# Identity products on TensorE before x arrives, and x loaded as two pairs of token tiles

## The chip, the cores and the metric

The kernel runs on the eight cores of one Trainium2 chip, each core with its own copy of the program and its own share of the tokens. The time of a run is the device time of the slowest core, in microseconds. Before the change it is 142.48 us, the median of three runs (142.28 to 142.95). The engines of a core are named as in the profile: PE is TensorE's matmul part and PEld its weight loads, DVE is VectorE, ACT is ScalarE, POOL is GpSimd, and SP is SyncE, which issues the DMAs.

## The reference

A transformer layer with layer norms ahead of its two halves. Shapes: x is 4 x 512 x 512 (f32), the attention has 32 heads of 16, the feed-forward part has 1376 inner columns and weights that are rounded to -1, 0 or 1 times a scale.

```python
def _layernorm(x, axis=-1, eps=1e-05):
    m = jnp.mean(x, axis=axis, keepdims=True)
    v = jnp.var(x, axis=axis, keepdims=True)
    return (x - m) / jnp.sqrt(v + eps)

x = x + attention(_layernorm(x), Wq, bq, Wk, bk, Wv, bv, Wo, bo)   # causal
x = x + ffn(_layernorm(x), w_gate, w_up, w_down)                   # ternary weights
```

## The kernel before, in words

Two cores share one batch of 512 tokens. Each computes keys and values of all 512 tokens and takes every second token as a query, 256 in all. The core's x is `xk`, 512 tokens of 512 columns; `xa` holds it as four tiles (`NT` = 4) of 128 tokens, a token on a partition.

The start, which the change touches, goes like this on each engine:

- SP issues the four loads of x, one tile each (L319 to L321), each with its own semaphore `x_loaded[tt]`. Behind them it issues the key and query weights of the first block (`wk0`, `wq0`), the columns, `wv`, `bv`, the rest of `wk` and `wq`, and the eight pieces of the gate and up weights (L328 to L336). Then it waits for all four transpositions (L337) and issues `wo`, whose tile `wo_sb` takes the place of `xa`, and the rest.
- POOL writes the constants: `ident`, the 128x128 identity in f32 (L361 to L364), then masks and ones. Then it computes the reciprocal root of the variance for each tile (L354 to L356).
- DVE goes through the tiles (L658 to L666): it waits for the load of tile tt, takes its statistics (L661), mean and variance (`moments`), and then normalises tile tt - 1 in place (L665), for which it waits for POOL's root.
- PE waits for `ident`, then transposes a normalised tile in four pieces of 128 columns into one PSUM bank (`x_transposed`, L734 to L738; banks 4 to 7 for the four tiles). After the third tile it multiplies the first half of the keys' first block (`keys(0, 0, c)`), transposes the fourth tile, does the second half of that block, and then the first block of the queries (`queries`, which waits for all four tiles in `xT`). What follows is an order written out by hand (`PE_ORDER`, `DVE_ORDER`, `ACT_ORDER`, `POOL_ORDER`), the same for every core.
- ACT copies each transposed tile from its bank to `xT` (L514), where the tokens stand as columns in their own order. The queries read every second column of `xT`, the keys halves of 256 columns, the values tiles of 128.

Each f32 product of 128 rows stands in the trace as two records; a transposition of a tile stands as four. PSUM bank 3 is first written by a value product of the long order.

Of the kernel before, what the change touches and what calls it, by code (L numbers as in the profile page):

```python
# [11 lines left out]
P = 128  # L12
# [3 lines left out]
LQ = L // SHARE  # L16
QT = LQ // P
NT = L // P
NC = D // P
# [26 lines left out]
HF = D // HALVES  # L46
PROBS = (2, 3)
XT_BANK = 4
ROUND = 1.5 * 2.0 ** 23

RAW = ([(0, c, 1, P, I) for c in range(NC)] + [(1, c, 1, P, I) for c in range(NC)]
# [94 lines left out]
def preln_block(nc, xk, cols, wk0, wq0, wk, wq, wv, bv, wo, bo, wg, wu, wd, out):  # L146
    ctx = ExitStack()
    with ctx:
        def sb(name, shape, dt, where=ctx):
            return where.enter_context(nc.sbuf_tensor(name, shape, dt))  # L150

        def sem(name):
            return ctx.enter_context(nc.semaphore(name))
# [3 lines left out]
        xT = sb("xT", [P, NC, L], F32)  # L157
# [16 lines left out]
        ident = sb("ident", [P, P], F32)  # L174
# [10 lines left out]
        def region(first, then):  # L185
            with ExitStack() as early:
                a = [sb(*x, early) for x in first]
            with ExitStack() as late:
                b = [sb(*x, late) for x in then]
            size = max(sum(4 * x.shape[1] * x.shape[2] for x in a), 0)  # L190
            return a, b, size

        def hold(name, nbytes):
# [13 lines left out]
        early_probs, late, n = region(  # L207
            [(f"probs0_{s}", [P, QH, HOME[0]], F32) for s in range(PROBS[0])],
            [("x2n", [P, QT, D], F32)] + [(f"{x}{s}", [P, 2, P], F32) for x in ("gate_s", "inter") for s in range(2)])
# [3 lines left out]

        ps = ctx.enter_context(nc.psum_tensor("ps", [P, 8, 512], F32))

        x_loaded = [sem(f"x_loaded{t}") for t in range(NT)]
        xr_loaded = sem("xr_loaded")
        cols_loaded = sem("cols_loaded")
        wk0_loaded = sem("wk0_loaded")
# [91 lines left out]
        def raw(n):  # L311
            m, c, k, rows, _ = RAW[n]
            return (wg_sb, wu_sb, wd_sb)[m][0:rows, c:c + k, :], (tg, tu, td)[m][0:rows, c:c + k, :]
# [2 lines left out]

        @block.sync
        def _(sp):
            x_t = xk.rearrange("(t p) d -> t p d", p=P)  # L319
            for tt in range(NT):  # L320
                sp.dma_start(xa[:, tt, :], x_t[tt]).then_inc(x_loaded[tt], 16)  # L321

            def load_raw(n):
                m, c, k, rows, _ = RAW[n]
                src = (wg, wu, wd)[m][P * c:P * (c + k - 1) + rows, :].rearrange("(k p) n -> p k n", p=rows)
                sp.dma_start(raw(n)[0], src).then_inc(raw_loaded[n], 16)

            sp.dma_start(wk0_sb[:], wk0).then_inc(wk0_loaded, 16)  # L328
            sp.dma_start(wq0_sb[:], wq0).then_inc(wq0_loaded, 16)
            sp.dma_start(columns[:], cols).then_inc(cols_loaded, 16)  # L330
            sp.dma_start(wv_sb[:], wv).then_inc(wv_loaded, 16)
            sp.dma_start(bv_sb[:], bv.partition_broadcast(P)).then_inc(bv_loaded, 16)
            for dst, src in ((wk_sb, wk), (wq_sb, wq)):
                sp.dma_start(dst[:], src).then_inc(wqk_loaded, 16)
            for n in range(GU_RAW):
                load_raw(n)  # L336
            sp.wait_ge(xT_ps, NT)  # L337
            sp.dma_start(wo_sb[:], wo.rearrange("(c p) n -> p c n", p=P)).then_inc(wo_loaded, 16)
            sp.dma_start(bo_sb[:], bo.partition_broadcast(P)).then_inc(bo_loaded, 16)
            own = xk.rearrange("(t p two) d -> two p t d", p=P, two=SHARE)[SHARE - 1]  # L340
            sp.dma_start(xr[:], own).then_inc(xr_loaded, 16)
            for n in range(GU_RAW, len(RAW)):
                load_raw(n)
            for k, (tt, at, n) in enumerate(OUTS):
                sp.wait_ge(y_ready, k + 1)
                sp.dma_start(out.rearrange("(t p) d -> t p d", p=P)[tt][:, at:at + n],
                             xr[:, tt, at:at + n]).then_inc(stored, 16)
            sp.wait_ge(stored, 16 * len(OUTS))

        @block.gpsimd  # L350
        def _(g):
# [6 lines left out]
            def constants():  # L358
                pool.memset(minus_half[:], -0.5).then_inc(half_ready, 1)
                pool.memset(minus_round[:], -ROUND).then_inc(half_ready, 1)  # L360
                pool.memset(ident[:], 0.0).then_inc(ident_ready, 1)  # L361
# [45 lines left out]
            def rounded(n, h):  # L407
# [3 lines left out]
                part = raw(n)[0].rearrange("p k n -> p (k n)")[:, I // 2 * h:I // 2 * (h + 1)]  # L411
                pool.tensor_scalar(part, part, winv[:, m:m + 1], ROUND, ALU.mult, ALU.add).then_inc(round_ready, 1)

            def rounded_down(n):
                g.wait_ge(thr_step, THR_STEPS[2])
                part = raw(n)[0]
                pool.tensor_scalar(part, part, winv[0:part.shape[0], 2:3], ROUND, ALU.mult, ALU.add).then_inc(round_down_ready, 1)

# [30 lines left out]
        def _(a):  # L449
            act = nc.scalar  # L450
# [60 lines left out]
            act.activation(scratch[:], minus_half[:], ACT.Exp).then_inc(table_loaded, 1)  # L511
            for n in range(NT):
                a.wait_ge(xT_ps, n + 1)
                act.activation(xT[:, :, P * n:P * n + P], ps[:, XT_BANK + n, :].rearrange("p (c t) -> p c t", c=NC),  # L514
                               ACT.Copy).then_inc(xT_ready, 1)
            a.wait_ge(cols_loaded, 16)
            for kind, *x in ACT_PLAN:
# [18 lines left out]
        def _(v):  # L536
            dve = nc.vector

            def moments(tt, scale):

                v.wait_ge(stats_ready, tt + 1)
                dve.bn_aggr(mv[:, tt, :], stats[:, tt, :]).then_inc(mv_ready, 1)
                v.wait_ge(mv_ready, tt + 1)
                dve.tensor_scalar(rstd[:, tt:tt + 1], mv[:, tt, 1:2], EPS, scale ** -2, ALU.add, ALU.mult).then_inc(var_ready, 1)
# [112 lines left out]

            for tt in range(NT + 1):  # L658
                if tt < NT:
                    v.wait_ge(x_loaded[tt], 16)  # L660
                    dve.bn_stats(stats[:, tt, :], xa[:, tt, :]).then_inc(stats_ready, 1)  # L661
                    moments(tt, 1.0)
                if tt:
                    v.wait_ge(rstd_ready, tt)
                    dve.tensor_scalar(xa[:, tt - 1, :], xa[:, tt - 1, :], mv[:, tt - 1, 0:1], rstd[:, tt - 1:tt],  # L665
                                      ALU.subtract, ALU.mult).then_inc(xn_ready, 1)  # L666
# [26 lines left out]
        def _(pe):  # L693
            mm = nc.tensor.matmul
# [32 lines left out]
            def open_bank(u, g=0):  # L727
                bank = BANKS[u][g]
                at = USERS[bank].index((u, g))
                if at:  # L730
                    released(*USERS[bank][at - 1])
                return bank

            def x_transposed(n):  # L734
                pe.wait_ge(xn_ready, n + 1)
                for c in range(NC):
                    i = nc.tensor.transpose(ps[:, XT_BANK + n, P * c:P * c + P], xa[:, n, P * c:P * c + P], ident[:])  # L737
                i.then_inc(xT_ps, 1)  # L738
# [134 lines left out]
                    "wsum": weight_sums, "wo": output_projection, "x2": x2_transposed, "gu": gate_up, "dn": down}  # L873
            pe.wait_ge(ident_ready, 2)
            for n in range(NT - 1):
                x_transposed(n)
            for c in range(NC // 2):
                keys(0, 0, c)
# [60 lines left out]
```

## Time and profile before

| | us |
|---|---|
| median of the runs | 142.48 (142.28 to 142.95) |
| the profiled execution, its own time | 143.7 |
| its span on the slowest core, core 5 | 141.3 |
| spans of the other seven cores | 138.2 to 139.3 |
| PE busy in the span | 125.8 (89%) |
| ACT / DVE / POOL busy | 80.2 / 79.2 / 57.3 |

The profile is of one execution and shows its slowest core. The span runs from the core's first instruction to its last; 2.4 us of the execution's own time lie around it. The engines are busy side by side, so the shares don't add up to one. The page also has the span in 40 slices of 3.5 us, with the busy share of each engine in tenths and the TensorE clock that was granted.

### The profile page before, as it was taken

The page shows a single profiled execution, that of the slowest core. Times are in us where ns is not written, and L with a number is a line of the kernel's source. Part 1 is how long each engine was busy: PE and PEld are TensorE (multiplying, and loading weights), DVE is VectorE, ACT ScalarE, POOL GpSimd, SP SyncE. Part 2 cuts the span into 40 slices and gives each one's busy share as a digit, 9 for nine tenths or more (in the row PEclk, how much of TensorE's full clock was granted, in tenths as well). Part 3 has the DMA queues.
Part 4 walks back from the last instruction along what each step waited for, and adds up shares of the span by engine and source line. Part 5 has one row for each costly group of instructions (what it writes and reads, how often), then busy time and mean ns, then how long its engine had stood idle before and what let it go on. Part 6 is the DMA issues. An engine that isn't in the chain of part 4 may idle for free.

```text
span 141.3 us, 3952 instructions; the slowest of 8 cores (138.2 to 141.3 us)
## 1 busy us (share of the span) xinstructions
PE 125.8 (89%) x1536; PEld 93.4 (66%) x1536; DVE 79.2 (56%) x257; ACT 80.2 (57%) x138; POOL 57.3 (41%) x115
## 2 busy tenths in 40 slices
PE   0179997999999999959879997999999999999992
PEld 0148874576777685736455554879978766599981
DVE  0880235753455986759982996796276265432221
ACT  4033202089899998689876878726957603224320
POOL 7540000320099969563795016315564321203320
PEclk9999998999999999999977999999999999999999
DMA  4999999999999930000000000000000000010002
GB/s 117 202 306 294 357 327 344 284 285 312 321 269 306 343 125 2 5 0 0 5 2 0 5 0 0 5 0 5 5 5 0 5 0 0 5 74 5 2 0 74
DMA packets 5601, 15.52 MB, mean 110 GB/s; under 512 B 624, under 2 KB 880, under 8 KB 5456
## 3 DMA queue, kind: packets, MB, share of 16 engines
q1 hardware_dynamic: 5584, 15.28, 35.2%
q8 instruction: 12, 0.20, 0.6%
q14 instruction: 5, 0.04, 0.1%
HBM read 14.76 MB, written 0.52 MB: 108 GB/s over the span
## 4 chain that ended last, share of the span: by engine, by line
PE 82%; DVE 8%; issue 4%; DMA 3%; ACT 1%; SPq 1%; DVEq 0%
PE ps L854 14%; PE ps L764 13%; PE ps L775 10%; PE ps L788 10%; PE ps L803 8%; PE ps L867 7%; PE ps L816 7%; PE ps L751 5%; PE ps L833 4%; DMA xa<-in_xk 3%; DVE ps L563 3%; PE ps L795 1%; PE ps L737 1%; DVE stats L661 1%; PE ps L841 1%
## 5 line engine op out<-in xcount | busy, mean ns | idle before, releaser
L563 DVE CUSTOM_DVE_ANT_0 ps<-ps,future 128x256 f32<-128x256 f32 (+1 forms) x64 | 33.8, 590 | 14.2 <-PE ps L788 14.2
L464 ACT ACTIVATE probs<-ps 128x384 f32<-128x384 f32 (+1 forms) x32 | 20.9, 702 | 13.6 <-PE ps L803 13.5
L397 POOL TENSOR_SCALAR_AFFINE_SELECT probs<-probs 128x128 f32<-128x128 f32 (+1 forms) x48 | 15.2, 339 | 27.8 <-ACT probs L464 27.6
L764 PE MATMUL ps<-xT,wk_sb 128*128 128x256 f32 x64 | 20.9, 443 | 0.0
L775 PE MATMUL ps<-wv_sb,xT 128*128 128x256 f32 x64 | 18.4, 399 | 0.0
L803 PEld LDWEIGHTS ps<-q_sb,k_sb 32*128 32x128 f32 x384 | 12.5, 186 | 7.2 <-issue 5.6
L788 PE MATMUL ps<-k_sb,q_sb 32*128 32x256 f32 (+1 forms) x128 | 15.2, 544 | 1.9 <-DVE mx L563 0.7
L803 PE MATMUL ps<-q_sb,k_sb 32*128 32x128 f32 (+1 forms) x384 | 14.3, 277 | 2.7 <-issue 1.0
L764 PEld LDWEIGHTS ps<-xT,wk_sb 128*128 128x128 f32 x64 | 12.7, 217 | 4.7 <-issue 2.8
L775 PEld LDWEIGHTS ps<-wv_sb,xT 128*128 128x128 f32 x64 | 11.4, 193 | 3.7 <-issue 1.9
L423 POOL TENSOR_TENSOR il<-inter,ih 128x256 f16<-128x256 f32 (+1 forms) x12 | 7.5, 629 | 15.2 <-ACT ih L508 15.2
L456 ACT ACTIVATE k_sb<-ps,columns 128x256 f32<-128x256 f32 x16 | 8.2, 563 | 9.1 <-PE ps L764 9.1
L816 PEld LDWEIGHTS ps<-probs,v_aug 128*32 128x32 f32 x384 | 9.8, 111 | 4.3 <-issue 2.8
L816 PE MATMUL ps<-probs,v_aug 128*32 128x128 f32 (+1 forms) x384 | 11.8, 263 | 0.6 <-DVE mx L563 0.4
L854 PE MATMUL ps<-x2h,tg 128*128 128x128 f16 (+1 forms) x88 | 12.2, 219 | 0.0
L854 PE MATMUL ps<-x2h,tu 128*128 128x128 f16 (+1 forms) x88 | 12.2, 219 | 0.0
L854 PE MATMUL ps<-x2l,tu 128*128 128x128 f16 (+1 forms) x88 | 12.2, 219 | 0.0
L854 PE MATMUL ps<-x2l,tg 128*128 128x128 f16 (+1 forms) x88 | 12.2, 219 | 0.0
L503 ACT ACTIVATE gate_s<-ps 128x256 f32<-128x256 f32 (+1 forms) x12 | 4.4, 366 | 13.0 <-PE ps L854 12.7
L737 PE MATMUL ps<-ident,xa 128*128 128x128 f32 x16 | 4.4, 429 | 7.5 <-DVE xa L665 7.5
L648 DVE TENSOR_TENSOR inter<-ps,gate_s 128x256 f32<-128x256 f32 (+1 forms) x12 | 4.8, 401 | 11.0 <-ACT gate_s L503 11.0
L788 PEld LDWEIGHTS ps<-k_sb,q_sb 32*128 32x128 f32 x128 | 5.4, 192 | 7.0 <-issue 6.7
(80 smaller groups left out, 241.8 us busy)
## 6 DMA issues: line engine op xcount, KB each, us to landing
wg_sb<-in_wg SPq DMA_DIRECT2D x4, 688.0 KB, 17.2
wu_sb<-in_wu SPq DMA_DIRECT2D x4, 688.0 KB, 25.0
wd_sb<-in_wd SPq DMA_DIRECT2D x5, 512.0 KB, 16.3
xa<-in_xk SPq DMA_DIRECT2D x4, 256.0 KB, 4.2
wv_sb<-in_wv SPq DMA_DIRECT2D x1, 1024.0 KB, 9.3
wo_sb<-in_wo SPq DMA_DIRECT2D x1, 1024.0 KB, 27.2
wk_sb<-in_wk SPq DMA_DIRECT2D x1, 768.0 KB, 11.8
wq_sb<-in_wq SPq DMA_DIRECT2D x1, 768.0 KB, 13.3
```

The costliest lines, as they stand in the source:

```text
L397: pool.affine_select(out=part, in_=part, compare_op=ALU.is_ge, fill=0.0, base=SHARE - 1, pattern=[[0, part.shape[1]], [SHARE, DIAG]], chan ...
L423: pool.tensor_tensor(il[0:m, n:n + k, part], inter[u % 2][0:m, 0:k, :], ih[0:m, n:n + k, part], ALU.subtract).then_inc(il_ready, 1)
L456: act.activation(k_sb[:, 2 * blk + e, part], unit_bank(("kK"[half], blk))[:, 0:LQ], ACT.Identity, bias=col(f"k{e}{blk}"), scale=col(rows)) ...
L464: act.activation(probs[qt][t % PROBS[qt]][:, 2 * n:2 * n + 2, 0:SCOLS[qt]], ps[:, bank:bank + 2, 0:SCOLS[qt]], ACT.Exp, scale=HD ** -0.5). ...
L563: dve.tensor_tensor_reduce(out=part, in0=part, in1=future[:, lo:L], scale=1.0, scalar=NEG, op0=ALU.add, op1=ALU.max, accum_out=mx[e][:, qt ...
L764: i = mm(unit_bank(("kK"[half], n))[:, 0:LQ], qk_weight(wk0_sb, wk_sb, n, c), xT[:, c, LQ * half:LQ * half + LQ], start=(c == 0), stop=(c ...
L775: i = mm(unit_bank(("vV"[late], n))[:, 0:HF], xT[:, c, at:at + P], wv_sb[:, c, HF * half:HF * (half + 1)], start=(c == 0), stop=(c == NC - 1))
L788: i = mm(ps[:, banks[g], 0:cols], q_sb[rows, t, queries_of(qt)], k_sb[rows, t, 0:cols], start=True, stop=True, tile_position=(32 * g, 0))
L803: i = mm(ps[:, banks[g], at:at + cols], k_sb[rows, t, P * kb:P * kb + P], q_sb[rows, t, P * qt + lo:P * qt + P], start=True, stop=True, ti ...
L816: i = mm(ps[32 * h:32 * h + 32, bank, lo:P], v_aug[:, kb, QH * blk + h, HD * e:HD * e + 2 * HD], probs[qt][t % PROBS[qt]][:, h, at:at + cols],
L854: i = mm(ps[0:m, bank, P * j:P * j + P], w[:, c, rows], x[:, c, queries_of(tt)], start=(c == 0 and x is x2h), stop=(c == NC - 1 and x is x2l))
L867: i = mm(unit_bank(u)[:, 0:cols], part[0:m, c, queries_of(tt)], td[0:m, c, at:at + cols], start=(c == 0 and part is ih), stop=(c == NI - 1 ...
```

## The change

Thirteen f32 products of the identity with itself are put ahead of the first transposition, three ahead of the second and three ahead of the third. They write PSUM bank 3, which nobody reads before another product starts it anew. x is loaded in two loads in place of four: each takes 256 tokens, two neighbouring tokens on one partition (4 KB in a piece), so that tile 2h holds the even tokens of half h and tile 2h + 1 the odd ones. A tile's statistics wait for the load of its half. ACT puts the transposed tile back in token order: it writes every second column of `xT`.

```diff
+FIRST_FILL = (13, 3, 3)
+FILL_BANK = 3
...
-        x_loaded = [sem(f"x_loaded{t}") for t in range(NT)]
+        x_loaded = [sem(f"x_loaded{half}") for half in range(2)]
...
-            x_t = xk.rearrange("(t p) d -> t p d", p=P)
-            for tt in range(NT):
-                sp.dma_start(xa[:, tt, :], x_t[tt]).then_inc(x_loaded[tt], 16)
+
+            x_half = xk.rearrange("(h p two) d -> h p two d", p=P, two=2)
+            for half in range(2):
+                sp.dma_start(xa[:, 2 * half:2 * half + 2, :], x_half[half]).then_inc(x_loaded[half], 16)
...
-                act.activation(xT[:, :, P * n:P * n + P], ps[:, XT_BANK + n, :].rearrange("p (c t) -> p c t", c=NC),
+                half, odd = divmod(n, 2)
+                act.activation(xT[:, :, LQ * half + odd:LQ * half + LQ:2], ps[:, XT_BANK + n, :].rearrange("p (c t) -> p c t", c=NC),
                                ACT.Copy).then_inc(xT_ready, 1)
...
-                    v.wait_ge(x_loaded[tt], 16)
+                    v.wait_ge(x_loaded[tt // 2], 16)
...
+            def keep_busy(n):
+
+                for _ in range(n):
+                    mm(ps[:, FILL_BANK, 0:P], ident[:], ident[:], start=True, stop=True)
+
...
             for n in range(NT - 1):
+                keep_busy(FIRST_FILL[n])
                 x_transposed(n)
```

## Rows read from the trace of the kernel before

**Rows 1.** The page: PE's busy tenths and granted clock by slice; longest chain's shares.
```profile
PE   0179997999999999959879997999999999999992
...
PEclk9999998999999999999977999999999999999999
...
PE 82%; DVE 8%; issue 4%; DMA 3%; ACT 1%; SPq 1%; DVEq 0%
```

**Rows 2.** Waits, core 5: engine, tile, line <- releaser: total us, times, longest.
```profile
PE ps L737 <- DVE xa L665: 7.5, 3, 6.5
...
DVE stats L661 <- DMA xa<-in_xk: 4.0, 2, 3.8
```

**Rows 3.** Timeline, core 5, from 0 us: start, duration, engine, line, operation.
```profile
1.29 0.29 POOL L363 TENSOR_SCALAR_AFFINE_SELECT ident<-ident 128x128 f32<-128x128 f32 x1 [0.24 <-POOL ident L361]
...
3.75 0.70 DVE L661 BATCH_NORM_STATS2 stats<-xa 128x6 f32<-128x512 f32 x1 [3.75 <-DMA xa<-in_xk]
...
5.77 0.54 DVE L665 TENSOR_SCALAR xa<-xa,mv,rstd 128x512 f32<-128x512 f32 x1
...
6.59 0.69 DVE L661 BATCH_NORM_STATS2 stats<-xa 128x6 f32<-128x512 f32 x1 [0.28 <-DMA xa<-in_xk]
...
8.20 1.12 PE L737 MATMUL ps<-ident,xa 128*128 128x128 f32 x4 [0.65 <-DVE xa L665]
...
10.04 0.55 DVE L665 TENSOR_SCALAR xa<-xa,mv,rstd 128x512 f32<-128x512 f32 x1 [0.44 <-POOL rstd L356]
```

**Rows 4.** Chain in order of time, core 5: start, us, what.
```profile
1.70 4.87 DMA xa<-in_xk
...
9.66 1.11 PE ps L737 x4
10.77 1.71 PE ps L764 x4
12.48 0.85 PE ps L737 x4
...
14.89 1.81 PE ps L751 x8
```

**Rows 5.** Timeline of core 0 from 12 us.
```profile
12.23 0.60 PE L737 MATMUL ps<-ident,xa 128*128 128x128 f32 x4
...
12.87 0.60 ACT L514 ACTIVATE xT<-ps 128x512 f32<-128x512 f32 x1 [1.50 <-PE ps L737]
...
13.61 1.60 PE L751 MATMUL ps<-xT,wq_sb 128*128 128x256 f32 x6
```

**Rows 6.** Queries (L751): core 5 from the timeline, core 2 (first start to last).
```profile
14.73 1.52 PE L751 MATMUL ps<-xT,wq_sb 128*128 128x256 f32 x6
...
L751 PE MATMUL ps<-xT,wq_sb x32: 385/388/492, 14.5 to 54.5; 128*128 128x256 f32 x32
```

**Rows 7.** Spans and mean granted clock of two cores.
```profile
core 0: 138.2 us, clock 1.000
...
core 5: 141.3 us, clock 0.980
```

**Rows 8.** Windows, core 5: length; busy PE, PEld, DVE, ACT, POOL; PEclk; DMA; GB/s.
```profile
20.00:25.00 5.00, 4.26 (x28) 2.66 (x20) 2.93 (x14) 1.02 (x2) 0.00 (x0) 0.82 0.97 339
...
72.60:76.10 3.50, 3.48 (x29) 2.47 (x29) 1.52 (x5) 3.37 (x6) 3.39 (x6) 0.51 0.00 0
```

**Rows 9.** The four loads of x (L321), core 5, from issue to landing.
```profile
DMA to landing us min/median/max: 2.9/4.2/5.3
```

**Rows 10.** Gate weights, core 5: loads, first reader, issue to landing.
```profile
L326 SPq DMA_DIRECT2D wg_sb<-in_wg x4: 478/624/668, 6.3 to 8.2; - x4
L480 ACT ACTIVATE junk<-wg_sb x4: 1344/1347/1353, 29.3 to 36.5; 128x1376 f16<-128x1376 f32 x4
...
DMA to landing us min/median/max: 14.9/17.2/19.4
```

**Rows 11.** Windows of core 5 early in the load of x, same columns.
```profile
4.20:4.90 0.70, 0.00 (x0) 0.00 (x0) 0.63 (x4) 0.00 (x0) 0.00 (x0) 1.00 0.28 9
```

## Prediction

> **What bounds the kernel now.** I began with the page and the spans of the cores. The whole is a TensorE chain: the chain that ended last is 82% PE [rows 1], and the only stretch where PE has nothing to do for long is the start, 6.5 us until the first transpose [rows 2]. The waits name two links there: DVE waits for the DMA of x, and PE waits for DVE's normalised tiles. Next I read the start in order of time on core 5, the slowest [rows 3]. x arrives in four loads; DVE takes statistics of a tile (0.7 us), then its mean and variance, and normalises the tile before it (third statistics at 6.59, fourth tile normalised at 10.04 + 0.55 = 10.6). So from the third statistics to the fourth normalised tile there are 4.0 us, set by DVE and POOL, whatever PE does. PE transposes a tile when it is normalised.
>
> Then the chain in order of time [rows 4]. From 9.66 on it is PE that is late, not DVE: third transposition 1.11, four records of key products 1.71 (0.43 each), fourth transposition 0.85 (0.21 each); the eight query records after 14.7 take only 1.81 (0.23 each). A record of 128x256 costs 0.43 us before and 0.23 after. That is the slow level of TensorE's clock, 1.2 GHz, against 2.4, though the granted clock on the page reads 9 or 1.00 from the start [rows 1]; ahead of the fast pace lie idle time, transposes with gaps, and unbroken work with the key products in it. On core 0 the fourth transposition already runs at the fast pace, and its queries begin at 13.61, against 14.7 on core 5 and 14.5 on core 2 [rows 5, 6]. The spans follow: 138.2 on core 0, 141.3 on core 5 [rows 7]. Of core 5's surplus some 1.7 us is another thing, a stretch of 3.5 us at a granted clock of 0.51 after sparse work (half of 3.5) [rows 8].
>
> **The change, part by part.** (1) Thirteen identity products, as soon as ident is there. POOL ends it at 1.29 + 0.29 = 1.6 us [rows 3]. A product of f32 128x128 by 128 columns is two records of half the columns of a key record: two times 0.21 = 0.43 us at the slow level, 0.21 at the fast one (from 0.43 and 0.23 for 256 columns [rows 4]). All slow they last 5.5 us, to 7.1; with seven slow and six fast, 7 x 0.43 + 6 x 0.21 = 4.3 us, to 5.9. The first normalised tile is there at 5.77 + 0.54 = 6.3 now [rows 3] and, by (3), at about 7.2: so they are hidden, also if none runs fast. Without that cover they would cost up to 0.8 us for the first transposition, and nothing behind it, as DVE is a tile behind anyway.
>
> (2) Three products before the second and three before the third transposition: 3 x 0.21 = 0.64 us fast, 1.3 slow. They lie in the wait for DVE: the second and third transpositions start at 8.20 and 9.66, 1.5 us apart and set by DVE [rows 3, 4], and a fast transposition takes half of 0.85, 0.43. Room for 0.64, not quite for 1.3 with a slow transposition of 0.85 (then up to 0.6 late, once). Price 0, bounds 0 and 0.6.
>
> (3) x in two loads of 512 KB instead of four of 256. Bytes and order are the same; a partition takes 4 KB in a piece. What was loaded alone is now waited for in pairs: the first statistics wait for what was the second load, the third for what was the fourth. The four landings of now [rows 9]: 2.9 us after issue for the first, 5.3 for the last, issued at about 2.2, so 7.5; the third 4.87 after 1.70 [rows 4], 6.6; median 4.2, so the second is 2 x 4.2 - 4.9 = 3.5 after an issue at 1.2, so 4.7. The first half is thus at 4.7 and not 3.7, and the second at 7.5, not 6.6, if the transfers run as now; two issues fewer (0.4 each) and fewer first packets may give back 0.1 to 0.4. DVE's chain: from first statistics to third 6.59 - 3.75 = 2.84, or 2.6 with no wait in it. So the third statistics start at max(4.7 + 2.6, 7.5) = 7.5: 0.9 later. Bounds: 0.2 later (first half 4.2, second no obstacle) and 1.4 (second half at 8.0). What else stands on SP's queue (first key and query weights, columns, wv, wk, wq, wg) is issued 0.85 us earlier; it helps nobody: the gate weights are issued from 6.3 to 8.2, land at the latest 19.4 us later, at 27.6, and are first read at 29.3 [rows 10], and no load but x is in the list of waits.
>
> The transfer of x has a gap: from 4.2 to 4.9 us the core moved 9 GB/s [rows 11]. That gap stands between the second and the third load. The Trainium skill ("DMA: Bandwidth & Descriptors", Specifications) gives a core about 358 GB/s from HBM; an estimate by that figure alone is 2.9 us for the 1 MB of x, and by it both halves would be there before DVE asks for them. The trace doesn't agree for x as a whole, since the last load lands at 7.5; that result is rival B.
>
> (4) ACT writes xT to every second token. Its copy takes 0.60 us from PSUM to neighbouring tokens [rows 5]; no row shows a strided write of ACT. The query products read every second token at 0.23 a record, its fast pace [rows 4], the nearest row: price 0, bounds 0 and 0.6 (twice the time, once on the path).
>
> (5) The gain: third transposition and first keys at the fast level. On core 5, in time from the third statistics: third transposition starts 3.07 later; now transposition and four key records take 1.11 + 1.71 = 2.8 and then the fourth transposition starts; fast they take 0.43 + 4 x 0.22 (half of 0.43) + 0.1 of filling = 1.4. So it starts at 7.5 + 3.07 + 1.4 = 12.0 (the tile is normalised at 7.5 + 4.0 = 11.5, so PE is still the later one). From a fast fourth transposition to the queries are 13.61 - 12.23 = 1.38 us (ACT's copy in it) [rows 5]. Queries at 13.35, against 14.73: 1.4 us earlier on core 5, 0.9 lost and 2.3 won. Core 2: 14.5, so 1.1. Core 0: 13.61, so 0.2. After that the order is unchanged, DVE, ACT and PE move together, and no load is near its use, so the shift reaches the end.
>
> The sum for the profiled execution is 143.7 (span 141.3 and 2.4 around it) - 1.4 = 142.3, but it lies 1.2 above the median of the runs, 142.48, with the stretch at 0.51 in it. The median run ends with some core whose clock came late or was lowered later. I take 1.0 for it, between cores 2 and 5 on one side and the 0.2 of core 0 on the other: 141.5.
>
> **The rivals.** (A) As above, 141.5, own range 140.9 to 142.2. Chance 0.50.
>
> (B) The gap in the transfer doesn't come with larger pieces, or comes behind x. Then the third statistics wait for DVE alone: first half at 4.2 to 4.5, third statistics at 6.9, queries at 12.8, 0.6 better than A: 140.9. For it: the gap falls where the second load is through and the third hasn't landed [rows 4, 9], and larger pieces may need less. Against: the bytes are the same and so is their order, and a gap that comes by the time since the start comes again. 0.17.
>
> (C) The identity products don't raise the clock, or it is raised only with the keys as now. The twelve transposes ahead of the keys left it low [rows 3, 4], so not every use of PE counts. Beside it, the Trainium skill ("TensorE: Matmul & The Clock Gate", Part 4: PE-mode transpose) states that transposes don't count as busy in the same way; the trace agrees, with 0.21 us a transpose still in the fourth tile. Plain products are what preceded the rise now. If they fail here, all that is left is the load: 0.9 us later, 142.48 + 0.9 = 143.4. 0.08.
>
> (D) The clock rises and falls again in the wait for the second half. Between the last of the thirteen and the first key PE would have transposes and six products, with gaps. For it: core 5 was granted 0.51 from 72.6 on, after slices of the page in which PE was busy 5 to 8 tenths [rows 1, 8]. Against: that was one stretch of a whole execution. It decides if the fall comes before the fourth transposition: keys, transposes and queries at half pace give back 2.3 us and a part of the queries' 0.9, and the later load stays: 143.4 or more. 0.12.
>
> (E) The gain is eaten: a strided copy of 0.3 to 0.6, the second half at 8.0, or a stage like the one at 0.82 of the clock from 20 to 25 us, longer or earlier with the added work (5 x 0.18 = 0.9 us [rows 8]): 142.3. 0.13.
>
> **How the numbers follow.** Half a per cent, about what a measurement of this kernel can tell from no change, is 0.7 us: the bounds are 141.8 and 143.2. Faster: 0.37 of A's 0.50, B's 0.17, 0.01 of E: 0.55. Same: 0.13 of A, 0.11 of E, 0.03 of C and D: 0.27. Slower: 0.18. The range reaches from B (140.9 and its bound 0.6 lower) to C and D: 140.3 to 143.4.
>
> **What would show it.** Products from 1.7 us at 0.43 apart, 0.21 apart before 7 us on every core; third statistics at about 7.5 with a wait for the DMA; key records at 0.22 to 0.23 from the first; fourth transposition at 12.0, queries at 13.4 on all eight cores within 0.5; ACT's copy still 0.60. Wrong if key records stay at 0.43 (C, D), if the third statistics start at 6.9 (B) or past 8, or if the queries are early and the end isn't: then something behind, a load or an 0.82 stage, took it.

## The result, and the profile after

| | before | after |
|---|---|---|
| median of the runs beside each other (us) | 142.63 (20 runs) | 141.95 (20 runs, 141.04 to 143.48) |
| profiled execution, its own time | 143.7 | 141.97 |
| its span on the slowest core | 141.3 (core 5) | 140.2 (core 7) |
| spans of the other seven cores | 138.2 to 139.3 | 136.9 to 138.3 |

The ratio of after to before is 0.9937, with an interval of 0.9916 to 0.9959: faster by 0.6%. The ratios here and below leave out runs in which one die was disturbed as a whole, and many runs with half-clock stretches fall out with them (6 of the 20 here, and of the experiments below 7 of 12 in e1 and none in e2 and e5), so a ratio can look better than the medians of all runs, which stand beside it.

The page of the kernel after, slowest core: the span, PE's busy tenths and the granted clock by slice, the instruction queue, the shares of the longest chain.

```profile
span 140.2 us, 4025 instructions; the slowest of 8 cores (136.9 to 140.2 us)
...
PE   5969997999999999869879997999999999999992
...
PEclk9999999999999999999977999999999999999999
...
q8 instruction: 13, 0.21, 0.7%
...
PE 80%; DVE 10%; DMA 4%; issue 3%; ACT 1%; DVEq 0%
```

PE is now busy from the first slice on, where [rows 1] have 0 and 1. The chain still has 80% PE, and DVE's share rose from 8 to 10%: at the start the chain now goes through DVE for longer. The two slices at 7 of the clock, 70 to 77 us, are there as before.

The spans and mean granted clocks of after, three of its eight cores:

```profile
core 0: 138.3 us, clock 1.000
...
core 6: 136.9 us, clock 1.000
core 7: 140.2 us, clock 0.987
```

The start on core 7 in order of time, the view of [rows 3]:

```profile
1.63 5.63 PE L741 MATMUL ps<-ident 128*128 128x128 f32 x26 [1.63 <-POOL ident L366]
...
5.80 0.70 DVE L665 BATCH_NORM_STATS2 stats<-xa 128x6 f32<-128x512 f32 x1 [5.80 <-DMA xa<-in_xk]
...
8.28 0.69 DVE L665 BATCH_NORM_STATS2 stats<-xa 128x6 f32<-128x512 f32 x1
...
11.34 0.66 PE L746 MATMUL ps<-ident,xa 128*128 128x128 f32 x4
11.83 1.03 PE L773 MATMUL ps<-xT,wk_sb 128*128 128x256 f32 x4
12.70 0.60 PE L746 MATMUL ps<-ident,xa 128*128 128x128 f32 x4
...
13.33 0.63 ACT L518 ACTIVATE xT<-ps 128x512 f32<-128x512 f32 x1 [0.66 <-PE ps L746]
...
14.11 2.05 PE L760 MATMUL ps<-xT,wq_sb 128*128 128x256 f32 x8
```

The 13 identity products are 26 records, from 1.63 to 7.26 (on the eight cores they take 4.5 to 5.9 us, as the clock rises sooner or later among them). The third transposition takes 0.66 where [rows 4] have 1.11, and four key records 0.87 from start to next start (11.83 to 12.70) where [rows 4] have 1.71. But the first statistics start at 5.80 and not at 3.75 as in [rows 3], and the third at 8.28, with no wait in brackets: DVE is late from its first tile on, and the second half of x is not waited for.

The same view of core 6, the neighbour of core 7:

```profile
4.09 0.69 DVE L665 BATCH_NORM_STATS2 stats<-xa 128x6 f32<-128x512 f32 x1 [4.09 <-DMA xa<-in_xk]
...
6.56 0.69 DVE L665 BATCH_NORM_STATS2 stats<-xa 128x6 f32<-128x512 f32 x1
...
7.34 0.66 PE L746 MATMUL ps<-ident,xa 128*128 128x128 f32 x4
...
12.39 1.82 PE L760 MATMUL ps<-xT,wq_sb 128*128 128x256 f32 x7
```

Core 6 is 1.7 us ahead with its first and third statistics and with its queries. Over the eight cores, 0 to 7, the first half of x lands at 5.29, 4.38, 5.33, 4.26, 5.38, 4.59, 4.06 and 5.78 us: in each pair of neighbours (0 and 1, 2 and 3, ...) one is early and one late. The queries follow it: 13.79, 12.81, 13.66, 12.71, 13.71, 12.92, 12.39 and 14.11.

Windows of cores 0 and 1 during the load, with the columns of [rows 8], the last of them GB/s. Core 0 first:

```profile
1.70:2.60 0.90, 0.90 (x4) 0.90 (x5) 0.00 (x0) 0.57 (x2) 0.90 (x4) 1.00 0.40 46
2.60:4.30 1.70, 1.70 (x10) 1.70 (x9) 0.00 (x0) 0.00 (x0) 1.40 (x4) 1.00 0.85 311
4.30:5.30 1.00, 1.00 (x7) 1.00 (x6) 0.00 (x0) 0.00 (x0) 0.00 (x0) 1.00 1.52 352
```

and core 1:

```profile
1.70:2.60 0.90, 0.90 (x4) 0.90 (x5) 0.00 (x0) 0.57 (x2) 0.90 (x4) 1.00 0.84 209
2.60:4.30 1.70, 1.70 (x10) 1.70 (x9) 0.00 (x0) 0.00 (x0) 1.40 (x4) 1.00 0.98 381
4.30:5.30 1.00, 1.00 (x10) 1.00 (x9) 0.86 (x2) 0.00 (x0) 0.00 (x0) 1.00 1.26 193
```

From 2.6 to 4.3 us the two cores move 311 + 381 = 692 GB/s, and in the first 0.9 us core 1 moved 209 and core 0 only 46. So core 1 has its half 0.9 us sooner. PE runs ten records on core 1 from 4.3 to 5.3 and seven on core 0: core 1 has the fast pace already for a part of it, while the granted clock reads 1.00 for both. The gap of [rows 11] is no longer there in this last window (352 and 193 GB/s, where cores 0 and 1 of the kernel before moved 64 and 59). It comes later, between the two halves; core 0 and then core 1:

```profile
5.40:6.10 0.70, 0.70 (x6) 0.70 (x5) 0.67 (x2) 0.00 (x0) 0.00 (x0) 1.00 0.99 44
5.70:6.40 0.70, 0.54 (x5) 0.35 (x4) 0.63 (x3) 0.00 (x0) 0.45 (x1) 1.00 0.36 18
```

All eight cores have a half microsecond at 53 GB/s or less, starting from 5.1 to 5.8 us here and from 4.3 to 4.7 us before. DVE is at work on the first half meanwhile and doesn't feel it.

The Trainium skill ("Trainium Architecture — The Big Picture", What's actually on the chip) has two neighbouring cores on one HBM stack, and its page "DMA: Bandwidth & Descriptors" (Specifications) has 716 GB/s for the stack, half of it for each. The trace agrees with the sum, 692 for the pair, and with the pairs of neighbours; that the stack is where the late core loses its time is argued from this, not shown.

Which core of a pair is late isn't chance either. In the eight profiled runs with loads of 512 KB or two queues, the late core of each of the 32 pairs is the one whose first instruction has a time stamp of 12.0 to 12.6 us in the raw trace (the times shown here are counted from that instruction); its neighbour's stamp is 25 us to 6.7 ms. What the stamps count from isn't shown. In the kernel before, cores 4 and 5 have a stretch at a granted clock of 0.81 from 19.98 and from 19.78 us, and cores 6 and 7 from 37.17 and from 37.38. If such a stretch is one event for a pair, the cores with the stamp of 12 us, 5 and 6, start 0.2 us behind their neighbours (an estimate). Whether the later start is what makes a core late wasn't tried.

Now the end. The slowest core, 7, is not the slowest for its start alone. Windows around its half-clock stretch:

```profile
69.00:71.68 2.68, 1.64 (x29) 0.73 (x25) 2.33 (x6) 1.92 (x3) 2.68 (x3) 1.00 0.00 0
71.68:75.10 3.42, 3.42 (x25) 2.34 (x24) 1.31 (x5) 3.40 (x6) 3.18 (x6) 0.50 0.01 2
75.10:79.00 3.90, 3.90 (x38) 2.26 (x34) 2.91 (x10) 2.00 (x4) 0.00 (x0) 1.00 0.01 4
```

PE was busy for 1.64 of 2.68 us, then fully for 3.42 us at 0.50 of the clock: half of that, 1.7 us, is lost in it. It is the stretch of [rows 8]. The runs whose spans were taken give its weight (one run of 162 us before and one of 161 us after are left out). "Lowered" are cores with a mean clock under 0.995. By the mean clock (0.98 or less) 31 of the 65 after had two such stretches or more, and three of the 82 before. A core with one stretch takes 1.4 (after) to 1.6 us (before) longer than one that isn't lowered.

| | before | after |
|---|---|---|
| runs | 86 | 31 |
| mean span of the cores not lowered (us) | 139.0 | 138.0 |
| cores lowered | 82 of 688 | 65 of 248 |
| runs whose slowest core was lowered | 49 of 86 | 26 of 31 |
| mean span of the slowest core (us) | 140.4 | 140.3 |
| the run's time less that span (us) | 2.5 (1.8 to 3.1) | 1.8 (1.8 to 2.0) |

A core gains 1.0 us, as forecast. The slowest core of a run gains 0.1, less than the uncertainty of its mean after (0.2 us). What the time gained, 0.7 us, lies outside of the spans.

### The profile page after: what moved, and what is told of

Read it like the earlier page. It is cut to its first block, busy times and chain, and to the rows that moved or that the text cites. A ratio compares the mean times of both kernels' runs of the same rounds, so it can differ in the third digit from the quotient of the medians.

```text
span 140.2 us, 4025 instructions; the slowest of 8 cores (136.9 to 140.2 us)
## 1 busy us (share of the span) xinstructions
PE 129.0 (92%) x1574; PEld 97.3 (69%) x1574; DVE 79.0 (56%) x257; ACT 80.4 (57%) x138; POOL 57.3 (41%) x115
## 4 chain that ended last, share of the span: by engine, by line
PE 80%; DVE 10%; DMA 4%; issue 3%; ACT 1%; DVEq 0%
PE ps L863 14%; PE ps L773 12%; PE ps L784 10%; PE ps L797 10%; PE ps L812 8%; PE ps L876 7%; PE ps L825 7%; PE ps L760 5%; PE ps L842 4%; DMA xa<-in_xk 4%; DVE ps L567 3%; DVE stats L665 2%; PE ps L804 1%; DVE xa L669 1%; PE ps L746 1%
## 5 line engine op out<-in xcount | busy, mean ns | idle before, releaser
L773 PE MATMUL ps<-xT,wk_sb 128*128 128x256 f32 x64 | 19.1, 412 | 0.0
L812 PEld LDWEIGHTS ps<-q_sb,k_sb 32*128 32x128 f32 x384 | 12.5, 186 | 7.2 <-issue 5.6
L773 PEld LDWEIGHTS ps<-xT,wk_sb 128*128 128x128 f32 x64 | 11.6, 198 | 4.4 <-issue 2.7
L760 PE MATMUL ps<-xT,wq_sb 128*128 128x256 f32 x32 | 9.4, 393 | 0.0
```

The source lines that it names most:

```text
L760: i = mm(unit_bank(("q", n))[:, 0:LQ], qk_weight(wq0_sb, wq_sb, n, c), xT[:, c, SHARE - 1::SHARE], start=(c == 0), stop=(c == NC - 1))
L773: i = mm(unit_bank(("kK"[half], n))[:, 0:LQ], qk_weight(wk0_sb, wk_sb, n, c), xT[:, c, LQ * half:LQ * half + LQ], start=(c == 0), stop=(c ...
L812: i = mm(ps[:, banks[g], at:at + cols], k_sb[rows, t, P * kb:P * kb + P], q_sb[rows, t, P * qt + lo:P * qt + P], start=True, stop=True, ti ...
```

## The experiments

**Each part alone.** First the products without the paired loads:

```diff
-            x_half = xk.rearrange("(h p two) d -> h p two d", p=P, two=2)
-            for half in range(2):
-                sp.dma_start(xa[:, 2 * half:2 * half + 2, :], x_half[half]).then_inc(x_loaded[half], 16)
+            x_t = xk.rearrange("(t p) d -> t p d", p=P)
+            for tt in range(NT):
+                sp.dma_start(xa[:, tt, :], x_t[tt]).then_inc(x_loaded[tt], 16)
```

(the copy to `xT` and the waits are those of before again).

> The products alone, with the four loads of x and the order of tokens of the kernel before. Theory 1 (products win, pairing the loads costs): the third statistics start at 6.2 to 7.0 as before, key records run at 0.21 to 0.23 us from the first, the queries start 5.8 us after the third statistics, at 12.1 to 12.8 on all cores against 13.8 to 14.1 on the cores with a late first half in the changed kernel; time 141.0, 0.9 less than the changed kernel. Rival (the two loads are needed for the gain, or a load of its own per tile leaves PE too long without plain work and its clock falls again): queries not before 13.3 or key records at 0.43, time 141.9 or more.

Median 141.59 of 12 runs (139.38 to 142.24; 141.0 was expected) against 142.65 of before, ratio 0.9842 (0.9788 to 0.9897). The cores that are not lowered take 137.25, 1.7 less than before's 138.96. The timeline of core 1:

```profile
3.77 0.69 DVE L664 BATCH_NORM_STATS2 stats<-xa 128x6 f32<-128x512 f32 x1 [3.77 <-DMA xa<-in_xk]
...
6.71 0.69 DVE L664 BATCH_NORM_STATS2 stats<-xa 128x6 f32<-128x512 f32 x1 [0.38 <-DMA xa<-in_xk]
...
10.28 1.03 PE L772 MATMUL ps<-xT,wk_sb 128*128 128x256 f32 x4
...
12.52 1.82 PE L759 MATMUL ps<-xT,wq_sb 128*128 128x256 f32 x7
```

The statistics start where those of [rows 3] do, within 0.12 us, and the queries start at 12.52, against 14.73 and 13.61 in [rows 6] and [rows 5]. The queries of all cores start from 12.1 to 12.8. So the products do the work, and e1 is better than the change under study: 0.9 us on the mean span of the slowest core (139.4), 0.4 on the median.

Then the paired loads without the products:

```diff
             for n in range(NT - 1):
-                keep_busy(FIRST_FILL[n])
                 x_transposed(n)
```

> The two loads alone, without any identity product. Theory 1: third statistics at 7.0 to 8.3 as in the changed kernel, key records at 0.43 us until the clock rises, queries at 14.5 to 16.2; time 143.3 to 143.8, slower than before by 0.8 to 1.1. Rival (the larger pieces bring the weights or x sooner and pay for themselves): third statistics not later than before by more than 0.3, time 142.6 or less.

143.69 (143.16 to 144.84), ratio 1.0091 (1.0053 to 1.0129): slower. The cores not lowered take 139.64, 0.7 more than before. Core 5 of it, an early one:

```profile
9.79 1.11 PE L746 MATMUL ps<-ident,xa 128*128 128x128 f32 x4 [0.34 <-DVE xa L669]
10.70 1.91 PE L773 MATMUL ps<-xT,wk_sb 128*128 128x256 f32 x4
...
14.00 2.05 PE L760 MATMUL ps<-xT,wq_sb 128*128 128x256 f32 x8
```

The transposition and the keys have the slow pace of [rows 4] again. On the cores not lowered the parts add up: -1.7 and +0.7 make the -1.0 of the table above.

**Is it the pairing on a partition, or the size of a load?** Two loads, each of two of the old tiles, in pieces of 2 KB; ACT's copy is again to neighbouring tokens.

```diff
-            x_half = xk.rearrange("(h p two) d -> h p two d", p=P, two=2)
+            x_half = xk.rearrange("(h t p) d -> h p t d", p=P, t=2)
```

> The changed kernel with two loads and the products, but a load takes two tiles of 128 neighbouring tokens each, in pieces of 2 KB, and ACT copies to neighbouring columns. If it is the piece of 4 KB that makes the first half land at 5.3 to 5.8 us on one core of a pair (0, 2, 4, 7) and at 4.1 to 4.6 on the other, it lands here at 4.2 to 5.0 on all, as the second load of the kernel before, and the time is 141.3. If it is the waiting for 512 KB by one semaphore, whatever the pieces, the landings and the time are those of the changed kernel, 141.9.

143.78 (142.28 to 144.92), ratio 1.0024 (0.9975 to 1.0072). The first halves land, core 0 to 7, at 5.49, 4.14, 4.13, 6.48, 4.21, 6.33, 4.26 and 6.88: again one of each two is late, and the late ones by 0.2 to 1.1 us more than with pieces of 4 KB. A packet of 4 KB takes 159 ns in the median and one of 2 KB 84. So it isn't the pairing on a partition that costs but the load of 512 KB, and in these two profiled runs the long pieces make it less bad. The cores not lowered take 138.1, like after's 138.0; 38 of 96 are lowered here, and the median lies 1.8 above that of after: neither of the two expected times came. In the profiled run one of the lowered is core 7, whose first half is there at 6.88 only and whose clock falls at 9.15, while PE waits for DVE. The copies to every second token cost next to nothing: 0.63 to 0.65 us against 0.60.

**Do only plain products raise the clock?** Each product replaced by two transposes of the identity, which makes the same number of records.

```diff
-                for _ in range(n):
-                    mm(ps[:, FILL_BANK, 0:P], ident[:], ident[:], start=True, stop=True)
+                for _ in range(2 * n):
+                    nc.tensor.transpose(ps[:, FILL_BANK, 0:P], ident[:], ident[:])
```

> The changed kernel with each identity product replaced by two transposes of ident, which take the same time at either level of the clock (26, 6 and 6). If only plain products raise TensorE's clock, the fill stays at 0.21 us a record to about 7.2 us, transposes of x and the first key records run at half pace (0.43), queries start at 15 to 16, time 143.4. If any work raises it: as the changed kernel, records at 0.11 before 7.5 us, queries at 13.0 to 14.1, 141.9.

142.50 (140.32 to 143.78), ratio 0.9944 (0.9894 to 0.9993), and 137.98 us on the cores not lowered, the same as after. Core 0:

```profile
1.64 5.26 PE L741 MATMUL ps<-ident 128*128 128x128 f32 x26 [1.64 <-POOL ident L366]
...
11.12 1.03 PE L773 MATMUL ps<-xT,wk_sb 128*128 128x256 f32 x4
```

The keys are at the fast pace, on all eight cores. Transposes in an unbroken row raise the clock like products. The twelve of the kernel before left it low; they came with gaps. That the gaps are the reason isn't shown: in e7 below the six products are 12 records without a gap, and on seven of eight cores the clock stays low behind them too. The Trainium skill ("TensorE: Matmul & The Clock Gate", Part 4: PE-mode transpose) has it that they don't count as busy the same way; this run doesn't bear that out for f32 transposes.

**How many products, and where?** Six ahead of the first transposition in place of thirteen, on e1:

```diff
-FIRST_FILL = (13, 3, 3)
+FIRST_FILL = (6, 3, 3)
```

> Four loads, six products ahead of the first transposition in place of thirteen (to 4.2 us, not 7.2), then 3 and 3. Theory: the clock rises only on cores where it would be raised while the six run; on others key records are still at 0.43 us at 10 us and queries start past 13. If the number isn't needed: rise before 7.5 us on all cores and queries at 12.1 to 12.8 as with thirteen.

142.66 (two runs). Products end at 4.56 and PE then waits 1.74 us. A window of core 0:

```profile
8.00:14.80 6.80, 6.01 (x23) 5.47 (x24) 2.64 (x8) 1.36 (x3) 1.56 (x2) 0.50 0.95 296
```

The clock had risen at 4.6 and fell again at 8.0; the queries start at 15.47. On the other cores it rises between 9 and 10.7 us only, in time for the keys, and their queries start from 12.4 to 13.6, on three of them earlier than the 13 that was expected. Next, all thirteen, but none between the transpositions, on the kernel after:

```diff
-FIRST_FILL = (13, 3, 3)
+FIRST_FILL = (13, 0, 0)
```

> The changed kernel without the three and three products between the transpositions. Theory: they are hidden and not needed where the clock has risen late, but on cores where it rose early (4.5 us) the wait for the second half makes it fall again before the keys: at least one core shows a stretch at 0.5 between 8 and 14 us and queries 1.5 later. If they aren't needed at all: no such stretch on any core, queries 5.8 us after the third statistics on all.

142.2 (two runs). From 9.6 to 13.0 us, core 0 first:

```profile
9.60:13.00 3.40, 2.97 (x11) 2.38 (x11) 1.75 (x5) 1.26 (x2) 0.99 (x2) 0.50 0.89 268
```

and core 5:

```profile
9.60:13.00 3.40, 2.61 (x16) 2.22 (x16) 1.24 (x4) 1.89 (x3) 0.78 (x1) 1.00 0.91 227
```

Four of the eight cores (0, 1, 3 and 4) have such a stretch, 11 records in the place of 16, and queries from 14.7 to 15.6; the other four have them from 12.5 to 13.6. This is rival D, and the three and three products keep it away on all cores in both profiled runs of the kernel after (not on all in e3, e6 and e9). The expectation tied the fall to an early rise, which isn't so: core 5, the first to rise (4.7 us), kept its clock, and core 1, which rose at 7.1, lost it.

**Can the gain be had at the end too?** Ten more products in the sparse stretch ahead of the half-clock ones, on e1. They write a bank that the next unit of PE's order starts anew, and they wait for that bank as the unit itself would (`keep_busy` takes the bank as a second argument). `MID_FILL` names the unit, and gives the bank's index and the number of products.

```diff
+MID_FILL = {("max", 0, 6): (3, 3), ("score", 0, 5): (0, 2), ("max", 1, 2): (1, 1), ("score", 0, 7): (2, 4)}
...
             for kind, *x in PE_PLAN:
+                if (kind, *x) in MID_FILL:
+                    g, n = MID_FILL[(kind, *x)]
+                    keep_busy(n, open_bank((kind, *x), g))
```

> Four loads as before and the 13, 3, 3 products, with ten more identity products where PE waits between 58 and 71 us (3 ahead of the maxima of quad 6, 2 ahead of the scores of quad 5, 1 ahead of the last tile's maxima of quad 2, 4 ahead of the scores of quad 7), each into a bank that has been released. Theory: the stretches of 3.4 us at half the clock that start between 60.8 and 72.7 us set the slowest core of most runs and cost 1.7 us each; with the waits filled they become rarer or vanish, all cores show a mean granted clock of 0.998 or more, time 139.5 to 140.2 against 141.6 of the products alone. Rival: a stretch comes from something else than what PE does there (a limit of the chip), then as many cores as before show 0.987 or 0.975 and the time is that of the products alone plus up to 0.3.

139.71 (139.18 to 140.03, six runs) against 142.90, ratio 0.9767 (0.9732 to 0.9802). The slowest core of the profiled run, its page:

```profile
span 137.8 us, 4067 instructions; the slowest of 8 cores (136.9 to 137.8 us)
...
PEclk9999999999999999999999999999999999999999
```

and in order of time and by windows, core 2:

```profile
67.10 0.38 PE L741 MATMUL ps<-ident 128*128 128x128 f32 x2
68.74 1.16 PE L741 MATMUL ps<-ident 128*128 128x128 f32 x8
```

```profile
66.00:69.00 3.00, 2.81 (x26) 1.31 (x19) 2.62 (x8) 2.73 (x4) 2.86 (x5) 1.00 0.00 0
69.00:72.00 3.00, 2.96 (x44) 2.47 (x44) 2.68 (x8) 2.23 (x6) 3.00 (x4) 1.00 0.01 3
72.00:76.00 4.00, 4.00 (x35) 2.41 (x34) 2.72 (x8) 3.53 (x5) 1.86 (x5) 1.00 0.02 4
```

The clock stays at 1.00 where [rows 8] have 0.51. Not one of the 48 cores of the six runs is lowered, and their mean span is 137.35: the ten products cost 0.1 us (137.25 in e1). The slowest core now takes 137.8 in the mean, 1.6 less than in e1 and 2.6 less than before. The repeat, in another set of runs:

> The four loads with 13, 3, 3 and the ten products of e5_mid, to repeat it: 139.7, no core below 0.995 in any run. If the first result was luck: some cores at 0.987 and a time over 140.5 in a third of the runs or more.

139.80 (139.65 to 140.21, six runs) against 142.91, ratio 0.9814 (0.9774 to 0.9853), again none of 48 cores lowered. This beats both kernels. The same ten on the kernel after:

> The changed kernel (two loads) with the same ten products between 58 and 71 us. Theory: as there, the half-clock stretches vanish and the rest is the load: 0.6 to 0.9 us above e5_mid, 140.3 to 141.0. Rival: no fewer stretches, 141.9 or more.

141.04 (140.74 to 142.07), ratio 0.9872 (0.9828 to 0.9916). Cores not lowered 138.15, 0.8 above e5: the price of the paired loads once more. The stretches in the middle are gone, but in two of the six runs the slowest core has one; in the profiled run it is core 7, at 8.6 to 12.0 us. Its first half of x had landed at 5.96 only. A late half makes PE's wait for DVE longer (2.1 us here, 6.48 to 8.59), and the clock can fall in it even with the three and three. It needn't: cores 3 and 5 of e3 wait for 2.9 and 2.8 us there and keep it.

**Can the loads be made quicker?** e5 with the second and fourth tile issued by ACT, so that two queues run side by side:

```diff
-            for tt in range(NT):
+            for tt in (0, 2):
                 sp.dma_start(xa[:, tt, :], x_t[tt]).then_inc(x_loaded[tt], 16)
...
+            for tt in (1, 3):
+                act.dma_start(xa[:, tt, :], x_t[tt]).then_inc(x_loaded[tt], 16)
```

> e5_mid with the second and fourth load of x issued by ACT, ahead of its table load, and the first and third by SP. If the issue on SP (0.42 us each) holds the loads back, the third tile lands 0.4 earlier, at 6.2 to 6.5, the queries start at 12.0 to 12.3 and the time is 139.3. If it is the gap in the transfer at 4.2 to 5.2 us, the third landing stays at 6.5 to 7.0 and the time at 139.7.

142.62 (141.1 to 143.38, and one run of 161.1), ratio 0.9961 (0.9922 to 1.0001): 2.9 us worse than e5, and neither of the expected times. DVE's first statistics on core 0:

```profile
4.02 0.69 DVE L668 BATCH_NORM_STATS2 stats<-xa 128x6 f32<-128x512 f32 x1 [4.02 <-DMA xa<-in_xk]
```

and on core 1:

```profile
6.47 0.69 DVE L668 BATCH_NORM_STATS2 stats<-xa 128x6 f32<-128x512 f32 x1 [6.47 <-DMA xa<-in_xk]
```

Cores 1, 2, 4 and 7 get their first tile at 5.6 to 6.5, their neighbours at 4.0. With one queue and loads of 256 KB the eight cores of the profiled run of e5 have it at 3.3 to 4.2. In these runs, the more a core asks for at once, the longer its neighbour waits for its first tile. The ten products are in this kernel too, and yet 23 of 88 cores are lowered (the run of 161.1 left out); in the profiled run it is core 7, from 8.46 us, again in the wait at the start.

**Controls.** The kernel before once more under a name of its own:

> The kernel before, once more beside the others, for the mean granted clock of each of its cores in every run. Theory: one core in seven or so shows 0.987 to 0.988 (one stretch of 3.4 us at half the clock) and a few 0.975 (two), and the slowest core of a run is nearly always one of them; time 142.7. If the stretches came only with the added products, no core is below 0.995 except by a stage at 0.81.

142.74 against 142.91, ratio 1.0022 (0.9986 to 1.0059): a difference of 0.4% can't be told from none. Sixteen of its 96 cores are lowered, one in six, and the slowest core in 8 of 12 runs. And the kernel after once more:

> The changed kernel once more: 141.9, about as many cores at 0.987 or 0.975 as in the kernel before (the change does nothing at 58 to 72 us); the cores at 1.000 end at 137 to 138.5, 1 less than such cores of the kernel before.

142.47 (140.24 to 143.53, and one run of 161.04) against 142.91, ratio 0.9878 (0.9826 to 0.993). The medians differ by 0.3%, less than in the first set (0.5%), the ratio by more; both say faster. Here the first halves land at 4.06, 5.78, 6.05, 4.17, 5.25, 4.35, 5.45 and 4.72: one of each two again, though not always the same one. As many lowered cores as in the kernel before were expected; they are 18 of 88 (the run of 161.04 left out) against 27 of 232.

**What lies outside of the span.** The DMA queues of core 0 of the kernel before, in a window from 139 to 142 us, after its last instruction at 138.2; kind, packets, MB, share:

```profile
q8 instruction: 1, 0.02, 2.1%
q14 instruction: 1, 0.01, 0.9%
```

and core 0 of the kernel after, from 138.4 to 142, its last instruction at 138.3:

```profile
q14 instruction: 1, 0.01, 0.7%
```

In the kernel before (all eight cores, six of eight in its control run) and in e2 (seven of eight) one more block of 16 KB of instructions is fetched, from about 1.9 us after the end of the span, and takes 0.9 to 1.4 us. In no profiled core of any kernel with the products is it there; they have 13 packets on that queue inside the span in the place of 12. The time outside of the span goes with it: 2.5 us in the mean before and 2.6 in e2, against 1.83 to 1.86 in every kernel with products. The Trainium skill ("Runtime: NRT & Kernel Launch", Instruction fetch mechanics) has an engine's instructions fetched in blocks of 16 KB, 256 instructions; the trace agrees on the size. Some 75 more instructions (3952 to 4025) would move the place of the block bounds, so that the last one falls into the span; that is the likely reason, and not shown. The control of the kernel before fits: the slowest core of its profiled run, core 7, is one of the two without the fetch, and 2.06 us of that run lie outside of the span. That this fetch is what the time waits for wasn't tried: a kernel with as many instructions that do nothing for the clock would tell.

## Why the prediction was right, and where it was wrong

141.5 was predicted and 141.95 measured; 0.98 us less than before were forecast and 0.68 came. The sum is near by luck: one of its terms failed, and another that was held constant stood in for it.

**(1) The thirteen products** held. They end between 6.2 and 7.6 us (to 5.9 or 7.1 were forecast), and the clock reaches its fast level between 4.5 and 7.5 us on all cores. On core 6 they made the first transposition late (7.34, the tile was normalised at 6.65), and with the three behind it the second too (8.51 for 8.11), which the step had ruled out; the third is on time again (9.62 for 9.57).

**(2) The three and three products** held as to the price, 0 at the third transposition and within its bound of 0.6 at the second (0.4 late on core 6): on core 7 the second transposition starts when its tile is there. What the step left out is what they are for: without them the clock falls on four of eight cores (e8).

**(3) The loads** came out with the right mean and the wrong picture. Third statistics were put at 7.5 on every core; they start at 6.56 to 8.28, 7.43 in the mean. The step took landings from one core of before and added them up; the trace of after shows two kinds of cores, first halves at 4.1 to 4.6 and at 5.3 to 5.8, and DVE's 2.5 us after the first half decide, not the second half, which makes it wait for 0.2 us at most (core 0). The loss measured by itself is 0.7 us (e2, and e1 beside after), forecast 0.9. By the estimate from the figure of the Trainium skill ("DMA: Bandwidth & Descriptors", Specifications) both halves would have been there before DVE asks. The first half wasn't on any core; the time went in the slow start (46 and 209 GB/s up to 2.6 us on cores 0 and 1) and, for the second half, in the gap.

**(4) ACT's copy**: 0.63 for 0.60. Price 0 held.

**(5) The gain** held to a tenth from the third statistics on. Key records at 0.22; from third statistics to fourth transposition 12.70 - 8.28 = 4.42 (forecast 12.0 - 7.5 = 4.5); from there to the queries 1.41 (1.38). Queries at 13.26 in the mean (13.35), but over 1.7 us and not within 0.5 on each side. The 2.3 us won were those of core 5, the latest of the trace of before; over all cores not lowered the products win 1.7 (e1). The shift reached the end of such cores: 1.0 us (1.7 less 0.7), the 1.0 of the forecast.

**The step that failed** is the last one, from the shift of a core to the time: "The median run ends with some core whose clock came late or was lowered later. I take 1.0 for it". The sentence names the right cores and then gives them the gain of the others. A core that is lowered later decides 26 of 31 runs after and 49 of 86 before, and cores are lowered more often, and twice, after the change. The slowest core's mean span went from 140.4 to 140.3. The forecast had this in its last sentence ("if the queries are early and the end isn't: then something behind, a load or an 0.82 stage, took it"), but it was neither of these two, and no rival had it as its mechanism. It also took the 2.4 us around the span as constant, and they fell by 0.7. That term was no part of the reasoning, and without it the kernel after would have been in the middle of "same".

**The rivals.** B came true in half: on all cores the third statistics wait for DVE, as it said, and on four they start at 6.56 to 7.08 (6.9 said); the other four are later than A. Its reason failed: the gap is still there, a microsecond later and between the halves. C's premise fell with e4: transposes count, so the slow transposes of the kernel before were no sign that they don't. D didn't happen in the profiled run of after, but it is real in e8, e7, e3, e6 and e9, on one core or more of each, and by its mechanism: a fall of the clock in or behind a wait for DVE, then half pace through transpositions and, in e7 and e8, keys; on every core with such a fall the clock is up again before the queries. E's copy cost 0.03, and in the 0.82 stage of [rows 8] the page after shows a 9.

**Open.** Why cores are lowered more often between 61 and 73 us, and twice, when the clock rose early: in the kernels with products 10 of 96 cores (e1), 19 of 160 (the first runs of after) and 13 of 80 (e4) have two stretches or more, and in e2, which rises late, none of 96. In e6 and e9 some stretches lie at the start, so a part of those of after may too; where they lie is known for the profiled runs alone. That the early kernel passes the sparse stretch at another time is a guess. What the time waits for outside of the span. And whether the ten products would do as well without the thirteen, which wasn't tried.

## What to carry to other kernels

A gain at the start of one core is a gain of the time only if the slowest core keeps it: take the spans and clocks of all cores over many runs, and see what the slowest has that the others have not. Here ten idle products in the sparse middle of the order were worth more than the paired loads could ever be, and the paired loads cost 0.7 us: a first tile that comes early and alone beats a larger transfer, above all when the neighbour loads in the same microseconds. Try the parts of a change one by one; the better half was hidden under the worse.

## What the runs showed of the hardware

- Of two neighbouring cores that load at the start, one is late. With 512 KB loads in pieces of 4 KB one has its first at 4.1 to 4.8 us and the other at 5.1 to 6.1 (24 pairs), in pieces of 2 KB at 4.1 to 4.3 and 5.5 to 6.9 (e3), with two queues at 4.0 and 5.6 to 6.5 (e9); with 256 KB loads all have it at 3.3 to 4.2, at most 0.9 apart. Two neighbours moved 692 GB/s together.
- The transfer of x has a gap of half a microsecond or more on every core, from 4.3 to 4.7 us with four loads (before) and from 5.1 to 5.8 with two (after).
- An unbroken row of f32 transposes of the identity raises TensorE's clock as products do.
- The clock falls in the middle of a kernel that looks busy: 1.64 of 2.68 us of PE busy ahead of it, then 3.42 us at 0.50; a core with one such stretch takes 1.4 to 1.6 us longer. Ten products of two records, 0.1 us in all on the span, keep it up (none of 96 cores lowered in e5 and its repeat).
- The granted clock of the page reads 9 or 1.00 before its first rise, while the records have the slow pace: the pace of records must be read there.
- In every kernel with the products, which has some 50 to 115 instructions more, the time outside of the span is 0.7 us shorter, and one 16 KB block of instructions is fetched within the span in the place of behind it. That the one causes the other isn't shown.
